# Cross attention over 16 chunks: the context keys, values and last tables loaded once a batch

**Profile.** How to read it: one execution, slowest core, us unless ns; L and a number is a source line. 1 busy time by engine, 2 the same in 40 slices (tenths; PEclk the granted TensorE clock), 3 DMA queues, 4 the chain that set the end, 5 groups by cost and what they waited for, 6 DMA issues and landing times.

```text
span 1923.7 us, 33872 instructions
## 1 busy us (share of the span) xinstructions
PE 1670.2 (87%) x12897; PEld 1054.0 (55%) x12897; DVE 1112.0 (58%) x2221; ACT 977.0 (51%) x2024; POOL 265.5 (14%) x344
## 2 busy tenths in 40 slices
PE   6798888898989999898989989897989899888666
PEld 5444444564647565564646565554656465556445
DVE  4557666657475665756576665756575756613312
ACT  3246656554555555554655555453555555553222
POOL 5211311201211021201211020101010100001000
PEclk9999989998999999998999999998999999998677
DMA  6903324345141414335141413336040404040310
GB/s 180 209 29 123 76 64 91 73 83 108 44 91 48 94 42 88 77 78 113 49 90 49 92 38 72 70 71 115 22 91 29 85 27 90 13 87 27 60 35 6
DMA packets 188880, 140.87 MB, mean 73 GB/s; under 512 B 41987, under 2 KB 179117, under 8 KB 188461
## 3 DMA queue, kind: packets, MB, share of 16 engines
q1 hardware_dynamic: 188653, 138.68, 32.8%
q10 hardware_dynamic: 64, 0.02, 0.0%
HBM read 90.40 MB, written 47.71 MB: 72 GB/s over the span
## 4 chain that ended last, share of the span: by engine, by line
PE 63%; DVE 19%; ACT 6%; DMA 5%; issue 5%; SPq 3%; ACTq 0%; POOL 0%; DVEq 0%; POOLq 0%
PE ps_last L1566 10%; PE ps_o L1649 9%; DVE mxh L1309 9%; PE ps_max L1622 8%; PE ps_last L1575 6%; PE ps_s L1637 6%; PE ps_pre L1434 4%; PE ps_cross L1538 3%; PE ps_pre L1442 3%; DMA qst<-parts_s 2%; DVE mx L1234 2%; PE ps_cross L1524 2%; PE ps_last L1442 2%; ACT probs L1026 1%; DVE hT L1268 1%
## 5 line engine op out<-in xcount | busy, mean ns | idle before, releaser
L1309 DVE TENSOR_REDUCE mxh<-ps_max 128x1 f32<-128x512 f32 x1024 | 668.1, 683 | 402.8 <-PE ps_max L1622 400.7
L1080 ACT ACTIVATE probs<-ps_s 128x512 f32<-128x512 f32 x1024 | 555.8, 598 | 341.8 <-PE ps_s L1637 336.8
L1622 PE MATMUL ps_max<-kst,qst 96*128 96x512 bf16 x1024 | 389.1, 397 | 96.0 <-DVE mxh L1309 66.3
L1637 PE MATMUL ps_s<-qst,kst 98*128 98x256 bf16 x2048 | 325.1, 282 | 1.2 <-ACT probs L1080 0.7
L1649 PE MATMUL ps_o<-probs,vg 128*17 128x256 f32 x4096 | 287.8, 398 | 6.4 <-ACT probs L1080 6.4
L1637 PEld LDWEIGHTS ps_s<-qst,kst 98*128 98x128 bf16 x2048 | 201.3, 100 | 94.7 <-issue 15.0
L1622 PEld LDWEIGHTS ps_max<-kst,qst 96*128 96x128 bf16 x1024 | 98.1, 98 | 239.6 <-DVE mxh L1309 161.8
L1026 ACT ACTIVATE probs<-ps_cross 77x512 f32<-77x512 f32 x224 | 133.2, 595 | 86.8 <-PE ps_cross L1524 86.8
L1566 PE MATMUL ps_last<-y_hi,wff_hi 128*128 128x256 f32 x464 | 147.5, 318 | 29.1 <-DVE hT L1268 17.9
L1649 PEld LDWEIGHTS ps_o<-probs,vg 128*17 128x17 f32 x4096 | 94.7, 99 | 140.0 <-issue 70.6
L1052 ACT ACTIVATE th<-ps_last,b_tanh 128x256 f32<-128x256 f32 x116 | 54.9, 473 | 166.7 <-PE ps_last L1566 166.4
(11 more groups left out here) (219 smaller groups left out, 1978.6 us busy)
## 6 DMA issues: line engine op xcount, KB each, us to landing
parts_s<-qk_parts SPq DMA_DIRECT2D x28, 384.0 KB, 3.1
o_s<-o_sb SPq DMA_DIRECT2D x64, 128.0 KB, 2.1
oT<-o_s SPq DMA_DIRECT2D x64, 128.0 KB
den<-o_s SPq DMA_DIRECT2D x64, 128.0 KB
o_s<-o_sb SPq DMA_DIRECT2D x32, 256.0 KB, 2.2
kst<-parts_s SPq DMA_DIRECT2D x16, 384.0 KB, 5.3
kst<-parts_s SPq DMA_DIRECT2D x48, 128.0 KB, 6.2
qst<-parts_s SPq DMA_DIRECT2D x64, 96.0 KB, 2.6
```

The source lines that it names most:

```text
L1080: nc.scalar.activation(probs[:, step % PR, 2 * pair:2 * pair + 2, :].rearrange("p j q -> p (j q)"), ps_s[pair][:, :], ACT.Exp, scale=SCALE ...
L1309: nc.vector.tensor_reduce(mxh[:, i // 2, i % 2:i % 2 + 1], ps_max[i % 2][:, :], AX_X, ALU.max).then_inc(g_mx, 1)
L1622: mm(ps_max[i % 2][:, :], qst[0:ROWS, h, q * P:(q + 1) * P], kst[0:ROWS, h, k * 512:(k + 1) * 512], start=True, stop=True).then_inc(g_mt, 1)
L1637: last = mm(ps_s[pair][:, j * CH:(j + 1) * CH], kst[:, h, kt * P:(kt + 1) * P], qst[:, h, :], start=True, stop=True)
```

**Timings so far.**

- time, median of 3 runs: 1926.23 us (1922.43 to 1927.23)
- the profiled execution's own time: 1925.45 us
- its span in the profile: 1923.7 us
- PE (TensorE) busy: 1670.2 us, 87%
- DVE (VectorE) busy: 1112.0 us, 58%
- ACT (ScalarE) busy: 977.0 us, 51%
- DMA, mean over the span: 73 GB/s, 140.87 MB
- chain that ended last: PE 63%, DVE 19%, ACT 6%, DMA 5%, issue 5%, SPq 3%

**Task.**

```python
x = attention(ln32(x, ln1_s, ln1_b), ln32(x, ln1_s, ln1_b), Wq1, Wkv1, Wo1, bo1) + x
x = attention(ln32(x, ln2_s, ln2_b), context, Wq2, Wkv2, Wo2, bo2) + x
x = geglu_ff(ln32(x, ln3_s, ln3_b), Wff1, bff1, Wff2, bff2) + x
...
qp = jnp.einsum('bsf,gf->bsg', q, Wq) + bq
kp = jnp.einsum('bsf,gf->bsg', k, Wk) + bk
vp = jnp.einsum('bsf,gf->bsg', v, Wv) + bv
attn = jax.nn.softmax(jnp.einsum('bqf,bkf->bqk', qp, kp), axis=-1)
return jnp.einsum('bqk,bkf->bqf', attn, vp) + q
```

**Change tried.** A chunk whose number isn't a multiple of four (CPB) no longer loads k2st, v2, m3, m3_b and vp: these stay in their buffers from the first chunk of the batch. The three tables of the last stage get a semaphore of their own (c_tab). VectorE's wait ahead of the last stage's normalisation now counts only the four transfers of sums and reciprocals, and TensorE waits for the tables where it first uses m3. In the first chunk of a batch the loads are issued where they were. The queries (q2st) and all transfers of sums, reciprocals and outputs are as before.

```diff
--- before.py
+++ after.py
@@ -347,6 +347,7 @@
         c_in = sem("mid_in_loaded")
         c_kv = sem("cross_ctx_loaded")
         c_v2 = sem("cross_v2_loaded")
+        c_tab = sem("last_tables_loaded")
         c_xb = [sem(f"{c}_x_bias") for c in ("mid", "last", "last_end")]
         c_den = [sem(f"{c}_den_loaded") for c in ("mid", "last")]
         c_rd = [sem(f"{c}_inv_den") for c in ("mid", "last")]
@@ -648,15 +649,19 @@
                 q2, k2 = [x.rearrange("x (e k) s -> x e (k s)", k=KD) for x in (q2st, k2st[:, :, :])]
                 sp.dma_start(q2[0:3 * DH, :, :], q2_s.rearrange("(o e x) k s -> o x e (k s)", o=NCH, e=H // KD)[o]
                              ).then_inc(c_q2stack, 16)
-                sp.dma_start(k2[0:3 * DH, :, :], k2_s.rearrange("(e x) b n -> b x e n", e=H // KD)[b]
-                             ).then_inc(c_kv, 16)
+                if o % CPB == 0:
+                    sp.dma_start(k2[0:3 * DH, :, :], k2_s.rearrange("(e x) b n -> b x e n", e=H // KD)[b]
+                                 ).then_inc(c_kv, 16)
                 for i in range(3):
                     rows = slice((3 + i) * DH, (4 + i) * DH)
                     sp.dma_start(q2[rows, :, :], q2_s.rearrange(
                         "(o e d t) k s -> o t d e (k s)", o=NCH, e=H // KD, t=3)[o, STACK[0][i]]
                                  ).then_inc(c_q2stack, 16)
-                    sp.dma_start(k2[rows, :, :], k2_s.rearrange(
-                        "(e d t) b n -> b t d e n", e=H // KD, t=3)[b, STACK[1][i]]).then_inc(c_kv, 16)
+                    if o % CPB == 0:
+                        sp.dma_start(k2[rows, :, :], k2_s.rearrange(
+                            "(e d t) b n -> b t d e n", e=H // KD, t=3)[b, STACK[1][i]]).then_inc(c_kv, 16)
+                if o % CPB:
+                    return
                 sp.wait_ge(c_av, o * 4)
                 sp.dma_start(v2[:, :, :], v2_s.rearrange("(b a p) n -> b p a n", b=B, p=CT)[b]).then_inc(c_v2, 16)
 
@@ -695,17 +700,21 @@
             def load_last(o):
                 sp.wait_ge(c_s3, o)
                 load_sums(oT2, o2_rows(o), c_o2)
-                b = o // (S // CH)
-                sp.dma_start(m3_b[:, :], m_s[D:D + 1, :].rearrange("a (b n) -> b a n", b=B)[b]).then_inc(c_o2, 16)
-                sp.dma_start(m3[:, :, :], m_s[0:D, :].rearrange("(k p) (b n) -> b p k n", p=P, b=B)[b]).then_inc(c_o2, 16)
+                if o % CPB:
+                    return
+                b = o // CPB
+                sp.dma_start(m3_b[:, :], m_s[D:D + 1, :].rearrange("a (b n) -> b a n", b=B)[b]).then_inc(c_tab, 16)
+                sp.dma_start(m3[:, :, :], m_s[0:D, :].rearrange("(k p) (b n) -> b p k n", p=P, b=B)[b]).then_inc(c_tab, 16)
 
             def load_last_inv(o):
                 sp.wait_ge(c_s3, o)
                 sp.wait_ge(c_inv[1], (o + 1) * 16)
                 load_inv(den2, o2_rows(o), c_o2)
+                if o % CPB:
+                    return
                 sp.wait_ge(c_av3, o)
                 sp.dma_start(vp[:, :, :], vp_s.rearrange("(b a p) n -> b p a n", b=B, p=CT)[
-                    o // (S // CH)]).then_inc(c_o2, 16)
+                    o // CPB]).then_inc(c_tab, 16)
 
             def last(o):
                 for _ in range(LAST_STEPS - 1):
@@ -1244,7 +1253,7 @@
                 def last(o):
                     yield
                     yield
-                    dve.wait_ge(c_o2, (o + 1) * 112)
+                    dve.wait_ge(c_o2, (o + 1) * 64)
                     norm_o(1, oT2, den2)
                     yield
                     yield
@@ -1497,7 +1506,7 @@
                     for f in range(2 * Q2F):
                         if f == 0:
                             pe.wait_ge(c_q2stack, (o + 1) * 64)
-                            pe.wait_ge(c_kv, (o + 1) * 64)
+                            pe.wait_ge(c_kv, (o // CPB + 1) * 64)
                             pe.wait_ge(c_o, o * 4)
                         else:
                             pe.wait_ge(c_mx, o * 2 * Q2F + f - 1)
@@ -1529,7 +1538,7 @@
                             g = max(0, h - 1) // G
                             pe.wait_ge(c_e, o * H + h + 1)
                             if g == 0:
-                                pe.wait_ge(c_v2, (o + 1) * 16)
+                                pe.wait_ge(c_v2, (o // CPB + 1) * 16)
                             if spare:
                                 pe.wait_ge(c_o, o * 4 + g)
                             for a in range(2):
@@ -1582,6 +1591,7 @@
                     turn(ps_last, x2).then_inc(c_T[2], 1)
                     yield
                     pe.wait_ge(c_y[2], o + 1)
+                    pe.wait_ge(c_tab, (o // CPB + 1) * 48)
                     for i in range(TT):
                         for k in range(KD):
                             mm(ps_last[:, i * CH:i * CH + CTX], den2[:, k, i * P:(i + 1) * P], m3[:, k, :],
```

**Effect.** New time over old: 0.9843, so faster.

| | before | after |
|---|---|---|
| time, median (runs beside each other) | 1926.73 us | 1894.19 us |
| lowest to highest | 1922.43 to 1927.26 us | 1888.0 to 1897.68 us |
| ratio | | 0.9843 (95% interval 0.9822 to 0.9864) |
| span of the profiled execution | 1923.7 us | 1892.2 us |
| moved | 140.87 MB | 129.37 MB |

The kernel became 1.6% faster, 32.5 us between the medians. 20 us were forecast; the measured time is just under the low end of the range, 1896 us.

What follows compares the result with a forecast made beforehand. The prediction took the chain through TensorE and VectorE as the bound, with the loads landing beside it. 10 us at four stops and 10.5 us in the drain made 20 us, so 1906 us; range 1896 to 1917 us.

Steps and rivals of the forecast that it cites:

- Most of the span hidden: Twelve of sixteen chunks: about 930 KB a chunk no longer moved, nearly all hidden beside busy TensorE and VectorE, with two exceptions.
- The four stops: TensorE's waits for query loads, about 15.8 us, where context loads go: each about 2.5 us shorter, 10 us in all.
- SyncE's issues: Ahead of the query loads at the four stops: five context-load issues at 0.43 us each, 2.3 us to go.
- "something" for the traffic: At the four stops: an unsized gain from less traffic around the query load, within about 2.5 us a stop.
- The drain: Last three chunks: VectorE's wait for vp, 12.2 us, goes and normalisation starts earlier; 4.5, 5 and 1 us, 10.5 us.
- The way to the other side: Earlier transfers shift the interleaving of VectorE's reductions and TensorE, 0.6 us a chunk, for 1934 us; chance of slower 0.02.

**Why the prediction was right on the direction and too small.**

**The main cause.** Four times, in the kernel before, TensorE stopped for queries that stood in the DMA queues behind 626 KB of context keys and values which the chunk did not need again, and ran at half clock behind each stop. Without these loads the last query load landed, at the fourth stop, 14.1 us after the first of its group was issued, and not 19.6 us; TensorE wants it after 15.1 us. All four stops vanished. Of the 31.4 us between the issues of the last output store in the two profiled executions, 24.2 us were won at the four stops: 14.2 us are the idle time, 9.9 us the slower work behind it. Keeping only the keys and values gave the whole gain (ratio 0.9838); keeping only the tables gave none (1.001).

**Most of the span hidden: right.** The prediction said that the removed loads land beside busy engines, apart from four stops and the drain. By the issue times of the sixteen output stores nothing was won between the stops: 10.8 us at chunk 1 and at chunk 3, 24.2 us at chunk 9 and at chunk 12.

**The four stops: the right places, the wrong size.** The prediction took 2.5 us off each, 10 us in all, and measured were 24.2 us. The step that failed is this term, in two halves.

- The delay was put down to SyncE's issues, 2.3 us, with "something" for the traffic. It was mostly the traffic. With ten transfers of 8 bytes in the places of the five big ones SyncE issued the last query, at the fourth stop, 8.0 us into the group, later than the 7.6 us of the kernel before, and it landed at 13.9 us, earlier than in any other kernel; the time was 1891.47 us. At the third stop the same transfers cost most: 2.5 us more of issues made the query 1.1 us later than in the kernel after, while the kernel before was 5.7 us later. The size could have been read from the kernel before: a query load of 32 KB that takes 11.93 us to land, where the median of such loads is 2.8 us, isn't moving its own bytes, it waits for those ahead. The DMA engines moved 145 GB/s there, and 626 KB at that rate are 4.4 us; 5.5 us were measured. The four waits were 3.2, 3.3, 4.3 and 5.0 us on the weight load, and so went entirely. This row of the kernel before shows the engines full in that stretch (window, us, busy us (instructions) of TensorE, of its weight load, of VectorE, ScalarE and GpSimd, granted clock, DMA share, GB/s; the share was 1.16):

```profile
1295.00:1310.00 15.00, 10.38 (x90) 5.33 (x89) 7.42 (x16) 7.01 (x16) 0.00 (x0) 0.96 1.16 145
```

- A stop cost more than its length, and the prediction gave the clock behind it no term. The same TensorE instructions, the first 47 behind the first stop and the first 39 behind each of the others, took 8.4, 8.3, 8.3 and 8.3 us in the kernel before, at a granted clock of 0.60 and three times 0.50 (the lower of the two levels, 1.2 GHz). In the kernel after they took 6.3, 5.7, 5.7 and 5.7 us at 1.00. That is 9.9 us. With all loads as before but the stops filled with idle multiplications, which kept TensorE busy and the clock at 1.00, they took 6.3, 5.7, 5.7 and 5.7 us as well, although TensorE came to them later than in the kernel before. The time as a whole agrees only roughly: the fillings were 12.0 us too long, and the kernel was 6.8 us slower (2 to 11), so that 5.2 us (1 to 10) came back. The Trainium skill, "TensorE: Matmul & The Clock Gate", section "HAM oscillation — how this bites in real kernels", describes this pattern: a wait for a DMA between multiplications sends the clock to half, and the next work starts cold. The trace agrees, with 4.49 us idle ahead of 8.3 us at 0.50. By it the term of the sum should have been the gap and the slow stretch behind it.

**The drain: right in kind, too large at the end.** The prediction took vp for what ends the wait and the reciprocals' store for what holds it up, and said 4.5, 5 and 1 us. The normalisation came 3.7, 4.8 and 1.3 us earlier against the output store ahead of it, and the denominators landed 4.03 us behind their second issue, where 3 us were assumed. At the output stores 2.1, 4.8 and 0.4 us of it were left, 7.3 us of the 10.5 us forecast. Between the first normalisation and the next output store 64.7 us passed, 63.1 us before. That difference is the clock as well: twelve multiplications by the tables m and m_b, just ahead of the store, took 4.17 us at a granted clock of 0.52, where they had taken 2.42 us at 1.00. Within the drain vp weighed little: with vp still loaded by each chunk, and only keys and values kept, the drain won 7.7 us, because the 16 KB of reciprocals no longer waited behind them. The prediction doesn't name one wait: in the middle chunk of the drain TensorE itself stood for 5.36 us until the context keys landed, at 1798.6 us. VectorE waited for vp until 1804.26 us, so this wait cost nothing of its own there, and it went with the same loads.

**The way to the other side** (a changed interleaving of VectorE and TensorE that costs 0.6 us a chunk, for 1934 us) didn't come: chunks without a stop took as long as before, to 0.1 us. For these two kernels that is in part luck. A wait of TensorE for VectorE's row maxima, 1.25 us each time, falls on other chunks in every kernel: with only the keys and values kept, the time against the kernel before moved by 2.2 us one way between chunks 4 and 7 and by 3.4 us the other way between chunks 9 and 12. The price was wrong too: 0.6 us in each of sixteen chunks are 10 us, which would have left 1916 us.

**What to carry to other kernels.**

A transfer that is small and takes several times its usual time to land (here 11.9 us, where 2.8 us was the median) is waiting for bytes issued ahead of it: size the gain by those bytes over the rate of that stretch (here 4.4 us, and 5.5 us measured), not by the issues that go. Put what an engine needs first ahead of what can wait, or drop what is loaded again without need; drops behind the urgent load buy nothing (the tables here). And count for each stop of TensorE of some microseconds the half clock behind it: here the work behind a gap of 2.8 to 4.5 us took 2.2 to 2.6 us more.

**What the runs showed of the hardware.**

- Issue time on SyncE was mostly hidden while the DMA engines had a backlog: at the fourth stop's place 2.7 us more of it ahead of the last query (8.0 against 5.3 us) let the query land no later, 13.9 against 14.1 us; at the third, 2.5 us more made it 1.1 us later. The Trainium skill, "DMA: Bandwidth & Descriptors", section "Queues, rings and completion order", says that on each DMA engine the descriptors of a queue are consumed in ring order; the landings here agree, since copies of 626 KB issued behind the queries delayed them by 0.5 us (14.6 us) and loads of the same size ahead by 5.5 us.
- Issues can hold SyncE while much is under way. With the copies behind the queries three issues held it for 5.94 us, where three such loads took about 0.43 us each otherwise.
- A transfer of 8 bytes took 0.3 us to issue; a row load of k2st 0.43 us.
- A float32 multiplication with 128x512 elements ran as two instructions of 0.44 us from start to start at full clock.
- TensorE's granted clock stood at 0.50 behind idle gaps of 2.85, 3.81 and 4.49 us, and from 1.4 us behind the end of one of 2.75 us. When the same gaps were filled with multiplications it stayed at 1.00.
